# Head, first rounds and tail rearranged, and the last two chunks of the transposed adjacency split into two fp32r parts, in a 16-graph convolution with max

## What was changed

From round 2 on all four chunks of the transposed adjacency are in two parts; the remainders of chunks 0 and 1 are subtracted on VectorE, those of 2 and 3 on GpSimd as before. x is rounded and split in all four chunks instead of three. Each round from 2 on has the same order: chunks 0 and 1 of the transposed adjacency are made in the round before (between the second maximum and `split_y` on VectorE), chunks 2 and 3 at the start of the round itself; `LATE` is gone. ScalarE and GpSimd take the parts of the adjacency in a new order. In the head, TensorE starts with two matmuls on a zeroed tile, computes z before it transposes x, and round 0's loads are shared between two queues; VectorE transposes the first adjacency earlier, and GpSimd makes the low parts for round 1 before it adds the bias. Loads and stores of a graph go in two transfers of every second partition instead of four of one chunk, x has three buffers instead of four, and two of the last four stores are issued by ScalarE.

```diff
@@ -24,11 +24,10 @@
 
 
 WHOLE_Z, SPLIT_Z = (0,), (1, 2, 3)
-WHOLE_Y, SPLIT_Y = (0, 1), (2, 3)
-FIRST_SPLIT = 1
-
-
-LATE = (1, 2, 3, 4)
+SPLIT_Y_VECTOR, SPLIT_Y_GPSIMD = (0, 1), (2, 3)
+
+
+AHEAD, OWN = (0, 1), (2, 3)
 
 
 ON_SYNC, ON_SCALAR = (0, 1), (2, 3)
@@ -45,10 +44,12 @@
     assert FEAT == P and OUT == P and NODES == 512
 
 
-    x_d = x.rearrange("g (h k e) f -> g k h e f", k=C, e=2)
-    adj_d = adj.rearrange("g (h k e) m -> g k h e m", k=C, e=2)
-    out_d = out.rearrange("g (h k e) f -> g k h e f", k=C, e=2)
-    bias_d = b.rearrange("(h k e) o -> k h e o", k=C, e=2)
+    x_d = x.rearrange("g (h k e) f -> g e h k f", k=C, e=2)
+    adj_d = adj.rearrange("g (h k e) m -> g e h k m", k=C, e=2)
+    out_d = out.rearrange("g (h k e) f -> g e h k f", k=C, e=2)
+    bias_d = b.rearrange("(h k e) o -> e h k o", k=C, e=2)
+    adj_chunks_d = adj.rearrange("g (h k e) m -> g k h e m", k=C, e=2)
+    out_chunks_d = out.rearrange("g (h k e) f -> g k h e f", k=C, e=2)
 
     blocks_d = adj.rearrange("g (i r) (q m) -> g q r i m", r=Q, q=4)
...
@@ -89,14 +90,14 @@
 
         blocks = ring("blocks", 3, [P, NODES // Q, P])
         a = ring("a", 3, [P, C, NODES])
-        xs = ring("xs", 4, [P, C, FEAT])
+        xs = ring("xs", 3, [P, C, FEAT])
         at = ring("at", 2, [P, C, NODES])
         a_hi = ring("a_hi", 2, [P, C, NODES], F32R)
         a_lo = ring("a_lo", 2, [P, len(SPLIT_Z), NODES], F32R)
         at_hi = ring("at_hi", 2, [P, C, NODES], F32R)
-        at_lo = ring("at_lo", 2, [P, len(SPLIT_Y), NODES], F32R)
-        x_hi = ring("x_hi", 2, [P, C - FIRST_SPLIT, FEAT], F32R)
-        x_lo = ring("x_lo", 2, [P, C - FIRST_SPLIT, FEAT], F32R)
+        at_lo = ring("at_lo", 2, [P, C, NODES], F32R)
+        x_hi = ring("x_hi", 2, [P, C, FEAT], F32R)
+        x_lo = ring("x_lo", 2, [P, C, FEAT], F32R)
         xt_hi = ring("xt_hi", 2, [P, NODES], F32R)
         xt_lo = ring("xt_lo", 2, [P, NODES], F32R)
         xb = ring("xb", 2, [P, C, FEAT])
...
@@ -184,12 +188,13 @@
         def maxima(g, q):
             return (NR - 1) * g + q
 
-        def loads(g, slots):
-            return 4 * 16 * (g // slots + 1)
+        def loads(g, slots, transfers):
+            return transfers * 16 * (g // slots + 1)
 
         def a_loads(g):
 
-            return loads(g, 3) - (64 if g % 3 == 0 else 0)
+            return loads(g, 3, 2) - (32 if g % 3 == 0 else 0)
+
 
         def after(eng, s, value):
             if value > 0:
...
@@ -207,40 +212,44 @@
 
         @block.sync
         def _(sp):
-            def load_a(g):
-                after(sp, a_hi_done, C * (g - 2))
+            def load_a(g, halves=(0, 1)):
+                for s in a_hi_done:
+                    after(sp, s, g - 2)
                 after(sp, a_lo_done, len(SPLIT_Z) * (g - 3))
                 after(sp, z_mm, g - 2)
-                for j in range(C):
-                    sp.dma_start(a[g % 3][:, j, :], adj_d[g][j]).then_inc(a_in[g % 3] if g else a0_in[j], 16)
+                for e in halves:
+                    sp.dma_start(a[g % 3][e:P:2], adj_d[g][e]).then_inc(a_in[g % 3], 16)
 
             def load_blocks(g):
                 after(sp, at_tr, C * (g - 2))
                 for q in ON_SYNC:
                     sp.dma_start(blocks[g % 3][q * Q:(q + 1) * Q], blocks_d[g][q]).then_inc(blocks_in[g % 3], 16)
 
-            def load_x(g):
-                after(sp, x_lo_done, g - 4)
-                after(sp, xt_tr, g - 3)
-                after(sp, xb_done, g - 3)
-                after(sp, y_mm, g - 3)
-                for k in range(C):
-                    sp.dma_start(xs[g % 4][:, k, :], x_d[g][k]).then_inc(x_in[g % 4], 16)
+            def load_x(g, halves=(0, 1)):
+                after(sp, x_lo_done, g - 3)
+                after(sp, xt_tr, g - 2)
+                after(sp, xb_done, g - 2)
+                after(sp, z_mm, g - 2)
+                if g in (3, 4):
+                    sp.wait_ge(y_mm, g - 2)
+                for e in halves:
+                    sp.dma_start(xs[g % 3][e:P:2], x_d[g][e]).then_inc(x_in[g % 3], 16)
 
             def store(g):
                 sp.wait_ge(o_done, C * (g + 1))
-                for k in range(C):
-                    sp.dma_start(out_d[g][k], o[g % 2][:, k, :]).then_inc(stored[g % 2], 16)
-
-            load_x(0)
-            load_a(0)
+                for e in range(2):
+                    sp.dma_start(out_d[g][e], o[g % 2][e:P:2]).then_inc(stored[g % 2], 16)
+
+            load_x(0, (0,))
+            for j in (0, 2):
+                sp.dma_start(a[0][:, j, :], adj_chunks_d[0][j]).then_inc(a0_in[j], 16)
             load_blocks(0)
             sp.dma_start(w[:], W[:, 0:FEAT, :].rearrange("r f o -> f r o")).then_inc(w_in, 16)
             load_x(1)
-            load_a(1)
+            load_a(1, (0,))
             load_blocks(1)
-            for k in range(C):
-                sp.dma_start(bias[:, k, :], bias_d[k]).then_inc(bias_in, 16)
+            for e in range(2):
+                sp.dma_start(bias[e:P:2], bias_d[e]).then_inc(bias_in, 16)
             load_x(2)
             load_a(2)
             load_blocks(2)
@@ -252,12 +261,12 @@
                 if g > 0:
                     store(g - 1)
 
-            for done, before, chunks in ((o_last_done, 0, LAST_ON_VECTOR), (o_done, C * (GRAPHS - 1), LAST_ON_SCALAR)):
-                for n, j in enumerate(chunks):
-                    sp.wait_ge(done, before + n + 1)
-                    sp.dma_start(out_d[GRAPHS - 1][j], o[1][:, j, :]).then_inc(stored[1], 16)
-            for s in stored:
-                sp.wait_ge(s, 64 * (GRAPHS // 2))
+            for n, j in enumerate(LAST_ON_VECTOR):
+                sp.wait_ge(o_last_done, n + 1)
+                sp.dma_start(out_chunks_d[GRAPHS - 1][j], o[1][:, j, :]).then_inc(stored_last, 16)
+            sp.wait_ge(stored[0], 32 * (GRAPHS // 2))
+            sp.wait_ge(stored[1], 32 * (GRAPHS // 2 - 1))
+            sp.wait_ge(stored_last, 64)
 
         @block.scalar
         def _(act):
@@ -269,13 +278,12 @@
             def split_a(g, j):
                 if g == 0:
                     act.wait_ge(a0_in[j], 16)
-                elif j == 0:
+                else:
                     act.wait_ge(a_in[g % 3], a_loads(g))
-                if j == 0:
                     after(act, z_mm, g - 1)
                     after(act, parts_done, 2 * (g - 1))
                 act.activation(a_hi[g % 2][:, j, :], a[g % 3][:, j, :], ACT.Copy,
-                               accum_out=sums[g % 2][:, j:j + 1]).then_inc(a_hi_done, 1)
+                               accum_out=sums[g % 2][:, j:j + 1]).then_inc(a_hi_done[j], 1)
 
             def split_at(g, k):
                 act.wait_ge(at_tr, C * g + k + 1)
@@ -291,9 +299,9 @@
...
@@ -320,82 +328,92 @@
                 after(act, max_done, maxima(g, 0))
                 if g == 0:
                     act.wait_ge(c_done, 2)
+                    act.wait_ge(warm_done, 1)
                 act.activation(best[:], rel_ps[0][:], ACT.Identity, bias=c_col[:, 0:1]).then_inc(first_done, 1)
 
             def normalize(g, chunks=range(C)):
                 act.wait_ge(shift_done, g + 1)
-                after(act, stored[g % 2], 64 * (g // 2))
+                after(act, stored[g % 2], 32 * (g // 2))
                 for j in chunks:
                     act.activation(o[g % 2][:, j, :], t[:, j, :], ACT.Identity, bias=shift[:, j:j + 1],
                                    scale=rstd[:, j:j + 1]).then_inc(o_done, 1)
 
+            act.dma_start(xs[0][1:P:2], x_d[0][1]).then_inc(x_in[0], 16)
+            for j in (1, 3):
+                act.dma_start(a[0][:, j, :], adj_chunks_d[0][j]).then_inc(a0_in[j], 16)
             load_blocks(0)
-            split_xt(0)
             for j in range(C):
                 split_a(0, j)
+            act.dma_start(a[1][1:P:2], adj_d[1][1]).then_inc(a_in[1], 16)
+            load_blocks(1)
+            split_xt(0)
             split_z(0)
-            load_blocks(1)
+            split_at(0, 0)
+            split_at(0, 1)
             act.wait_ge(w_in, 16)
             act.activation(w_hi[:], w[:], ACT.Copy).then_inc(w_hi_done, 1)
-            for k in range(C):
-                split_at(0, k)
+            split_at(0, 2)
+            split_at(0, 3)
+            split_y(0)
+            start_max(0)
+            spread_sums(0, range(C))
             load_blocks(2)
-            split_y(0)
-            spread_sums(0, range(C))
-            start_max(0)
             load_blocks(3)
-            for j in range(C):
-                split_a(1, j)
+            split_a(1, 1)
             round_x(1)
+            split_a(1, 2)
+            split_a(1, 3)
             split_xt(1)
+            split_a(1, 0)
 
             for g in range(1, GRAPHS):
                 more = g + 1 < GRAPHS
-                early = more and g + 1 not in LATE
-                if g in LATE:
-                    for k in range(C):
-                        split_at(g, k)
-                if early:
```

(173 more changed lines are left out.)

## The program it belongs to

```python
shifted = jnp.roll(eye, 1, axis=0)
A_fwd = [A1, A2, shifted]                       # A1 = A2 = adj
A_list = A_fwd + [jnp.swapaxes(a, 1, 2) for a in A_fwd]
A_list.append(eye)
A = jnp.stack(A_list, axis=0)
HW = jnp.einsum('bnf,rfo->rbno', features, W[:, :F]) \
   + jnp.einsum('rd,rdo->ro', W_edges, W[:, F:])[:, None, None, :]
AHW = jnp.einsum('rbnm,rbmo->rbno', A, HW)
out = jnp.max(AHW, axis=0) + b
return layernorm(x + out)                       # everything in fp32
```

## Where the time went without the edit

| | before |
|---|---|
| median of 3 runs | 238.3 us (236.6 to 238.96) |
| the profiled execution's own time; its span in the trace | 238.22 us; 236.4 us |
| mean granted TensorE clock | 0.973 of full speed |
| busy: TensorE matmul, VectorE, ScalarE, GpSimd | 210.3, 172.9, 167.9, 164.9 us |
| TensorE busy in 32-46, 60-74, 74-88, 102-116 us | 12.77, 13.19, 11.77, 14.00 us of 14 |
| granted clock in 24-32 us, 74-88 us | 0.79, 0.88 |
| DMA rate in 12-46 us; in 102-116 us | 274 to 278 GB/s; 218 GB/s |
| shares of the chain that ended last | PE 67%, POOL 12%, issue 8%, ACT 5%, DVE 3% |

### One profiled run, no edit

The page is one execution under the profiler, slowest core; times in us unless marked ns, Lnnn a source line. Parts: engine busy times, 40 slices in busy tenths (PEclk is TensorE's granted clock), DMA queues, the critical chain, the costliest instruction groups (busy, mean ns, idle before and its releaser), DMA issues.

```text
span 236.4 us, 3751 instructions
## 1 busy us (share of the span) xinstructions
PE 210.3 (89%) x889; PEld 146.0 (62%) x889; DVE 172.9 (73%) x372; ACT 167.9 (71%) x463; POOL 164.9 (70%) x225
## 2 busy tenths in 40 slices
PE   0678898999898699999999999999999999999930
PEld 0344666676575376767767676767676767676720
DVE  1345468867679569797979798887979797975761
ACT  2447368594968977988888888879797979781601
POOL 3001848959776996979788897979797979794211
PEclk9999799999999799999999999999999999999995
DMA  7999999999498795989789696979796950101011
GB/s 168 271 293 252 262 277 258 300 237 258 112 237 168 211 170 131 237 178 260 161 245 203 206 236 197 191 218 222 205 237 177 244 101 1 44 0 47 0 44 44
DMA packets 63077, 43.17 MB, mean 183 GB/s; under 512 B 4240, under 2 KB 54800, under 8 KB 63056
## 3 DMA queue, kind: packets, MB, share of 16 engines
q1 hardware_dynamic: 46032, 34.29, 59.0%
q10 hardware_dynamic: 16896, 8.39, 17.8%
q0 software_dynamic: 128, 0.26, 0.5%
HBM read 38.73 MB, written 4.19 MB: 182 GB/s over the span
## 4 chain that ended last, share of the span: by engine, by line
PE 67%; POOL 12%; issue 8%; ACT 5%; DVE 3%; DMA 2%; SPq 1%; ACTq 0%; POOLq 0%; DVEq 0%
PE rel_ps L624 10%; PE y_ps L645 10%; PE rel_ps L626 8%; PE rel_ps L625 8%; PE z_ps L638 4%; POOL a_lo L519 4%; PE z_ps L625 3%; PE z_ps L626 3%; PE z_ps L624 3%; POOL at_lo L525 3%; PE rel_ps L670 2%; PE y_ps L624 2%; PE back_ps L614 2%; PE y_ps L625 2%; PE xt_ps L607 2%
## 5 line engine op out<-in xcount | busy, mean ns | idle before, releaser
L519 POOL TENSOR_TENSOR a_lo<-a,a_hi 128x512 fp32r<-128x512 f32 x45 | 57.9, 1290 | 3.6 <-ACT a_hi L277 3.3
L285 ACT ACTIVATE at_hi<-at 128x512 fp32r<-128x512 f32 x64 | 39.8, 626 | 2.5 <-DVE at L397 2.5
L397 DVE STREAM_TRANSPOSE at<-blocks 128x512 f32<-128x512 f32 x64 | 40.0, 683 | 0.0
L277 ACT ACTIVATE a_hi<-a 128x512 fp32r<-128x512 f32 x64 | 39.5, 624 | 0.0
L525 POOL TENSOR_TENSOR at_lo<-at,at_hi 128x512 fp32r<-128x512 f32 x30 | 38.3, 1297 | 0.0
L424 DVE TENSOR_TENSOR best<-rel_ps,best 128x512 f32<-128x512 f32 x48 | 33.2, 692 | 6.8 <-PE rel_ps L626 3.5
L329 ACT ACTIVATE o<-t,shift,rstd 128x128 f32<-128x128 f32 x62 | 25.5, 483 | 14.4 <-POOL shift L570 14.4
L645 PE MATMUL y_ps<-at,xs 128*128 128x512 f32 x68 | 31.9, 594 | 1.4 <-DVE at L397 1.4
L421 DVE SCALAR_TENSOR_TENSOR best<-rel_ps,c_col,best 128x512 f32<-128x512 f32 x32 | 24.0, 750 | 7.5 <-ACT best L323 5.0
L531 POOL TENSOR_TENSOR x_lo<-xs,x_hi 128x384 fp32r<-128x384 f32 x15 | 15.1, 1005 | 16.3 <-ACT x_hi L296 16.3
L315 ACT ACTIVATE sum_rows<-z_ps,masks 128x128 fp32r<-128x128 f32 x64 | 20.7, 388 | 8.0 <-PE z_ps L620 7.8
(11 more groups left out here) (79 smaller groups left out, 484.6 us busy)
## 6 DMA issues: line engine op xcount, KB each, us to landing
a<-in_adj_dram SPq DMA_DIRECT2D x64, 256.0 KB, 4.3
blocks<-in_adj_dram ACTq DMA_DIRECT2D x32, 256.0 KB, 7.9
blocks<-in_adj_dram SPq DMA_DIRECT2D x32, 256.0 KB, 6.8
xs<-in_x_dram SPq DMA_DIRECT2D x64, 64.0 KB, 7.0
out_dram<-o SPq DMA_DIRECT2D x64, 64.0 KB, 2.5
w<-in_w_dram SPq DMA_DIRECT2D x1, 448.0 KB, 7.6
bias<-in_b_dram SPq DMA_DIRECT2D x4, 64.0 KB, 7.4
tables<-in_tables_dram POOLq DMA_DIRECT2D x1, 194.5 KB, 4.9
```

Of the source, the lines that this page charges most:

```text
L277: act.activation(a_hi[g % 2][:, j, :], a[g % 3][:, j, :], ACT.Copy, accum_out=sums[g % 2][:, j:j + 1]).then_inc(a_hi_done, 1)
L285: act.activation(at_hi[g % 2][:, k, :], at[g % 2][:, k, :], ACT.Copy, accum_out=sums[g % 2][:, C + k:C + k + 1]).then_inc(at_hi_done, 1)
L397: dve.transpose(at[g % 2][:, k, :], blocks[g % 3][:].rearrange("p i (h k e) -> p k i h e", k=C, e=2)[:, k]).then_inc(at_tr, 1)
L519: pool.tensor_tensor(a_lo[g % 2][:, SPLIT_Z.index(j), :], a[g % 3][:, j, :], a_hi[g % 2][:, j, :].bitcast(F32), ALU.subtract).then_inc(a_l ...
```

## Timing with the edit

New time over old: 0.950, so faster.

The changed kernel takes 226.24 us (median of 4 runs, 225.63 to 229.67), the kernel before 237.88 us: a ratio of 0.950, 95% interval 0.944 to 0.957. The execution at 229.67 us was in a slower state, which some executions of any of these kernels show, and ratios leave such executions out. The profiled execution took 225.63 us, with a span of 223.8 us.

A forecast was written before the change was run, and what follows sets the result against it. Steady rounds pass from TensorE's limit (12.52 us) to VectorE's (12.3 to 12.4). Early rounds, period, head and tail, 6.9 - 1 + 14 x 0.17 + 3 + 1 = 12.3 us, off 238.3 give 226 us, 8 times in 10 within 219 to 234.

The forecast's parts named there:

- their excess over the steady pace: Rounds 1 to 6: 6.9 us above five rounds at 12.52; one order from round 2 recovers all but about 1 us.
- the saving of TensorE: Steady round, two chunks of y in parts instead of whole: 0.34 us saved a round, down to 12.18.
- the step that failed: Steady rounds: VectorE becomes the limit at 12.3 to 12.4 us, leaving a gain of 14 x 0.17 us.
- The estimate: VectorE's work in a steady round: 12.52 - 1.5 idle + 1.3 for two subtractions = 12.3 us.
- The other failed step: Head: z first, at 0.43 instead of 0.64 us a record, and earlier low parts give some 3 us.
- the transfers' cap: Head: loads at 270 GB/s cap the gain of some 3 us; no size given for the cap.
- The tail: End of the kernel: two queues gain about 1 us.
- The strongest way to the other side: Steady rounds: late yt_lo makes TensorE wait, clock falls, 13.3 us a round, about 240 us; slower given 0.07.

## Looking back

### Why the prediction was right in the time and wrong in two of its terms

The time forecast was 226 us, the time measured 226.24, but two terms of the sum missed in opposite directions and covered each other.

The main cause of the gain is the early rounds. About half of the 12.6 us that the trace lost is their excess over the steady pace. In the kernel before, rounds 1 to 6 took 69.47 us where five rounds at 12.52 are 62.6, in the changed one 61.52 where five at 12.17 are 60.9: the excess fell from 6.9 to 0.7 us, 6.2 of them saved. The prediction said 5.9; that term held. More than half of the excess, 3.8 us, lay in the one round in which the old order switched: round 3 to 4 took 16.35 us. ScalarE there rounded four chunks of its own graph's transposed adjacency, then four of the next graph's adjacency, ahead of the high part of z, and TensorE waited and then ran at a granted clock of 0.57 from 80 to 84 us:

```profile
73.62 0.62 ACT L285 ACTIVATE at_hi<-at 128x512 fp32r<-128x512 f32 x1
...
78.53 0.57 ACT L301 ACTIVATE zt_hi<-z_ps 128x512 fp32r<-128x512 f32 x1
```

```profile
79.97 0.30 PE L620 MATMUL z_ps<-tables,sum_parts 128*128 128x128 f32 x1 [2.23 <-DVE zt_lo L407]
```

With the old order kept but switched in round 1, in the kernel before, the time fell by just 3.7 us, as the same eight roundings then delayed round 1 by 2.5 us. The new order, two chunks ahead and two in their own round, has no such round. With the old order put back in rounds 2 to 4 of the changed kernel, each of the two rounds that could be read took 0.94 us more, where rounds 1 to 2 and 2 to 3 of the kernel before had 1.1 and 1.2 us of excess.

The second part is TensorE's work in the steady round. Two chunks of y in parts take 1.39 instead of 1.72 us, and the period fell from 12.52 to 12.17 us, in the fourteen rounds that have the split, 2 to 15, 14 x 0.35 = 4.9 us, the last 0.35 of them in the tail. With these chunks whole again and all else as in the changed kernel, the period was 12.52 us and the time 230.0 us. The prediction had the saving of TensorE to a hundredth (0.34 us, 12.18), and then let VectorE take half of it back: 12.3 us of work, a period of 12.3 to 12.4, 0.17 us a round. That is the step that failed, a term of 2.4 us that measured 4.9.

VectorE's work was mis-sized by about a quarter of a microsecond: with one more instruction of 0.19 us on it the period was 12.23 to 12.25 us, so without that its work fits in about 12.05. The estimate added the new work to the old round less its idle time, as if every instruction kept the length that it had behind a wait. Without waits each starts before the one ahead of it has ended: the low part of y took 0.69 us of VectorE's round before and 0.57 now, the first two maxima 1.61 and 1.52, the low part of the transposed x 0.69 and 0.62. A timeline without gaps was no proof of a limit either. The two subtractions, sized at 1.3 us, took 1.59, but 1.38 to 1.42 us with the extra instruction, when VectorE came to them later. The first of the two waited inside itself for a subtraction of GpSimd to end, as the rows of the last section show, and the later it came the less it waited.

The other failed step is the head, said to give 3 us by z at its full-speed step, without the transposes of x ahead of it, and by earlier low parts; it measured 0.3. Round 0 did end 2.8 us sooner, but not through z: z ended at 13.82 us, before at 13.91, as TensorE waited 1.54 and 1.43 us for loads of the adjacency and had the granted clock at 0.50 from 10 to 12 us. Most of the 2.8 us, 2.2, came behind y: TensorE waited 1.89 us for VectorE's first maxima before and then had the granted clock at 0.50, now it waits 0.85 us for ScalarE and the clock stays at 1.00. So the size of this part came out right by luck. What the prediction also missed is what the earlier end would meet. ScalarE, which has to round the adjacency for round 1, stood 2.52 us in issuing a load, TensorE idled for 2.65 us, and the clock then fell to 1.2 GHz (a granted 0.50), so that z of round 1 started just 0.35 us sooner. This is shown: with those loads issued by SyncE, the low part of z in round 1 came at 31.30 instead of 35.10 us. The time did not fall (227.1 us), because TensorE then came for x of graph 3 before it landed, at 46 us, behind the block loads in SyncE's order. With that load moved ahead the time was 223.8 us, and x of graph 4 was the next to be late. So the head was held first by an issue and close behind it by the transfers. The prediction named the transfers' cap in half a sentence and gave it no price.

The tail was forecast at 1 us and measured 1.25, of which 0.34 is the last round's split and 0.9 the stores on two queues and what goes with them, which no run separates.

The strongest way to the other side, VectorE so late that TensorE waits in each round, did not come: TensorE is busy for 13.99 us or more in each 14 us from 46 to 214 us.

### What to carry to other kernels

When two engines look equally full in the trace, a small dead instruction on the one in doubt tells how near it is to a limit: here 0.19 us more of work moved the period by 0.07. A busy engine can be waiting inside an instruction, so compare the length of the same instruction with and without its neighbours. A pipeline that changes its order midway can pay for both orders in the round of the change, as here in round 4 and, moved, in round 1; an order that is spread over two rounds from the start had no such round. When a stretch is made shorter, ask which issue of a load on a computing engine will stand in the new path, and which load will be the next to come late.

### What the runs showed of the hardware that was not expected

VectorE's subtraction of two tiles in SBUF takes 0.65 to 1.22 us in the changed kernel (median 0.68), and is longer when it begins inside a GpSimd subtraction of two such tiles. In the kernel with x of graph 3 loaded early a pair took 2.31 us; VectorE's row, and GpSimd's in the same time:

```profile
41.73 2.31 DVE L416 TENSOR_TENSOR at_lo<-at,at_hi 128x512 fp32r<-128x512 f32 x2
```

```profile
41.60 1.29 POOL L543 TENSOR_TENSOR a_lo<-a,a_hi 128x512 fp32r<-128x512 f32 x1
42.91 0.59 POOL L565 TENSOR_TENSOR sums_hi<-sums,zeros 128x8 fp32r<-128x8 f32 x1
43.58 0.58 POOL L570 TENSOR_TENSOR sum_parts<-sums,sums_hi 128x32 f32<-128x32 f32 x1
```

The pair began while GpSimd was in a subtraction that ended at 42.89, and was some 0.9 us longer than in the kernel with the extra instruction (1.38 to 1.42 us). The first of GpSimd's two small operations takes 0.20 us at the shortest in this kernel, the second 0.25 at the median; here they took 0.59 and 0.58 us. The smaller difference between the changed kernel (1.59 us) and the one with the extra instruction goes the same way: GpSimd's subtraction ended 0.44 us after the pair began in the one, 0.26 us in the other. It is a wait and not a slower pace: in these three kernels each of the 39 subtractions on VectorE that began inside one on GpSimd ended 0.55 us after that one's end, whether 0.21 or 1.16 us of it had been left. In the last round GpSimd has no subtraction at that place, and the pair in the changed kernel takes 1.25 us:

```profile
204.79 1.25 DVE L415 TENSOR_TENSOR at_lo<-at,at_hi 128x512 fp32r<-128x512 f32 x2
```

The Trainium skill, "SBUF — State Buffer", section "SBUF: two separate sides", says that a VectorE operation with two SBUF inputs and a GpSimd operation that reads SBUF lock out one another for the whole instruction. The trace agrees, with the 0.55 us above.

Issuing a load is no fixed cost: of four issues of equal size by ScalarE in the head the first two took 0.32 and 0.51 us and the last 2.52 us, while the transfers moved 293 GB/s in 22 to 24 us and 375 in 24 to 26 with all their engines busy, and ScalarE's next computing instruction started only behind it.
